# Reordering the small work items beside the levels of a gated linear attention

## What was changed

In the table, selector 2 moves from level (0, 3) to (0, 2), ahead of query 2, and selector 3 now stands ahead of query 3. The logits move from (0, 5) to (1, 4), selector 1 of the coming group from (1, 4) to (1, 5), gate 2 from (1, 6) to (1, 3); gate 0 and key 0 of the coming group change places, and gate 1 and query 1. ScalarE makes the scaled copy of the coming group (X1) after (1, 3) instead of (1, 5). VectorE scales the last value tile ahead of the merge of (1, 0) instead of behind it. The key squares on VectorE stay where they were.

```diff
@@ -545,18 +545,18 @@
 
             BESIDE = {(0, 0): [("r", -1, 2), ("r", -1, 3), ("w", -1, 2)],
                       (0, 1): [("k", 0, 2), ("w", -1, 3), ("kv", -1, 1)],
-                      (0, 2): [("k", 0, 3), ("q", 0, 2)],
-                      (0, 3): [("s", 0, 2), ("q", 0, 3), ("s", 0, 3)],
+                      (0, 2): [("k", 0, 3), ("s", 0, 2), ("q", 0, 2)],
+                      (0, 3): [("s", 0, 3), ("q", 0, 3)],
                       (0, 4): [("f", -1, 1), ("v", 0, 0), ("x", -2, 0)],
-                      (0, 5): [("o", -1, 0), ("l", -2, 0), ("v", 0, 1)],
+                      (0, 5): [("o", -1, 0), ("v", 0, 1)],
                       (0, 6): [("o", -1, 1), ("v", 0, 2), ("t", 1, 0)],
                       (1, 0): [("r", 0, 0), ("v", 0, 3), ("r", 0, 1)],
                       (1, 1): [("w", 0, 0), ("w", 0, 1), ("kv", 0, 0)],
-                      (1, 2): [("k", 1, 0), ("a", 1, 0)],
-                      (1, 3): [("f", 0, 0), ("k", 1, 1)],
-                      (1, 4): [("s", 1, 0), ("q", 1, 0), ("s", 1, 1)],
-                      (1, 5): [("q", 1, 1), ("a", 1, 1)],
-                      (1, 6): [("a", 1, 2), ("a", 1, 3)]}
+                      (1, 2): [("a", 1, 0), ("k", 1, 0)],
+                      (1, 3): [("f", 0, 0), ("k", 1, 1), ("a", 1, 2)],
+                      (1, 4): [("s", 1, 0), ("q", 1, 0), ("l", -2, 0)],
+                      (1, 5): [("a", 1, 1), ("s", 1, 1), ("q", 1, 1)],
+                      (1, 6): [("a", 1, 3)]}
             STEPS = [(g, c, l) for g in range(NG) for c in range(2) for l in range(NL)]
             LEADING = [(kind, 0, n) for kind, n in (("k", 0), ("a", 0), ("k", 1), ("q", 0), ("s", 0), ("q", 1), ("s", 1), ("a", 1), ("a", 2), ("a", 3))]
             TAILING = [("r", NG - 1, 2), ("r", NG - 1, 3), ("w", NG - 1, 2), ("w", NG - 1, 3), ("kv", NG - 1, 1), ("x", NG - 2, 0),
@@ -822,7 +822,7 @@
                         elif (c, l) == (1, 4) and g:
                             act.wait_ge(s.out_root, g)
                             apply(PLAIN[ATTENDED], lambda t: OSUM[:, t, :], lambda t: OSUM[:, t, :]).then_inc(s.normed, 1)
-                        elif (c, l) == (1, 5) and g < NG - 1:
+                        elif (c, l) == (1, 3) and g < NG - 1:
                             if g:
                                 act.wait_ge(s.wo_read, g)
                             apply(PLAIN[COMING], tile_of(g + 1), lambda t: X1[:, (g + 1) % 2, t, :]).then_inc(s.x1_ready, 1)
@@ -983,6 +983,8 @@
                             update(g, c, l, i)
                         if (c, l) == (1, 0) and g:
                             add_residual(v, s, OB[0], (g - 1) % 2, g)
+                        if (c, l) == (1, 0):
+                            scale_values(g, 3)
                         if l < BLOCKS:
                             merge(g, c, l)
                         if (c, l) == (0, 0) and g >= 2:
@@ -997,8 +999,6 @@
                         elif (c, l) == (0, 6):
                             scale_values(g, 1)
                             scale_values(g, 2)
-                        elif (c, l) == (1, 0):
-                            scale_values(g, 3)
                         elif (c, l) == (1, 1):
                             states(g, 0)
                         elif (c, l) == (1, 2) and g:
```

## What the kernel has to compute

```python
x = x + _layernorm(_L0_attn_ref(_layernorm(x), Wq, Wk, Wv, Wa, ba, Wo, gamma, beta))
x = x + _layernorm(_L0_ffn_ref(_layernorm(x), gate_w, w_gate, w_up, w_down, ...))
...
# _L0_attn_ref, 8 heads of 64
xn = layernorm(x) * gamma + beta
q, k, v = heads(xn @ Wq), heads(xn @ Wk), heads(xn @ Wv)
alpha = sigmoid(heads(xn @ Wa + ba))
k = k / maximum(norm(k), 1e-12)
def step(S, inp):
    q_t, k_t, v_t, a_t = inp
    S = a_t[..., None] * S + k_t[..., None] * v_t[..., None, :]
    o_t = einsum('bhji,bhj->bhi', S, q_t)
    return (S, o_t)
return outs @ Wo + residual
```

## Baseline

| what | value |
|---|---|
| time, median of 3 runs | 1450.25 us (1449.38 to 1460.84) |
| the profiled execution | 1452.99 us, span 1451.2 us |
| mean granted TensorE clock | 0.956 |
| busy over the span: PE, DVE, ACT, POOL | 91%, 70%, 57%, 59% |
| PE busy in slices of 1/40 | 1799999999999999999999887699999999999997 |

### One profiled run, no edit

How to read it: one execution, slowest core, us unless ns; L and a number is a source line. 1 busy time by engine, 2 the same in 40 slices (tenths; PEclk the granted TensorE clock), 3 DMA queues, 4 the chain that set the end, 5 groups by cost and what they waited for, 6 DMA issues and landing times. The chain is left out here.

```text
span 1451.2 us, 49271 instructions
## 1 busy us (share of the span) xinstructions
PE 1322.1 (91%) x20656; PEld 1053.2 (73%) x20656; DVE 1010.3 (70%) x2161; ACT 824.5 (57%) x1512; POOL 852.5 (59%) x934
## 2 busy tenths in 40 slices
PE   1799999999999999999999887699999999999997
PEld 0578777877877777787787775467777777777775
DVE  0687787778778777776877886875565656565564
ACT  2455565565565557556556654365566666665564
POOL 2643674574475467456546625466666767676665
PEclk9898999989999999999999987899999999999998
DMA  8000000000000000000000000000000000000000
GB/s 228 7 4 3 3 3 3 3 3 3 4 3 3 3 3 4 3 4 3 3 3 3 3 3 1 1 8 8 9 8 8 7 7 7 7 7 14 7 8 15
DMA packets 17688, 15.56 MB, mean 11 GB/s; under 512 B 2785, under 2 KB 14929, under 8 KB 17489
## 3 DMA queue, kind: packets, MB, share of 16 engines
q1 hardware_dynamic: 17488, 12.65, 3.1%
HBM read 8.45 MB, written 4.19 MB: 9 GB/s over the span
## 5 line engine op out<-in xcount | busy, mean ns | idle before, releaser
L1307 POOL TENSOR_TENSOR HGL<-HG,HGH 128x512 fp32r<-128x512 f32 x224 | 289.6, 1297 | 175.3 <-ACT HGH L1252 172.9
L916 DVE TENSOR_TENSOR Z<-Z,TT 128x512 f32<-128x512 f32 x384 | 272.4, 750 | 89.9 <-PE L L679 79.5
L1343 DVE TENSOR_TENSOR TU<-SG,U 128x512 f32<-128x512 f32 x176 | 119.9, 681 | 146.0 <-PE U L292 80.2
L1259 ACT ACTIVATE SG<-G 128x512 f32<-128x512 f32 x224 | 133.1, 594 | 115.8 <-PE G L292 115.8
L1252 ACT ACTIVATE HGH<-HG 128x512 fp32r<-128x512 f32 x224 | 140.8, 629 | 61.2 <-DVE HG L1347 56.6
L757 ACT ACTIVATE Z<-PJ 128x512 f32<-128x512 f32 x64 | 38.4, 600 | 185.4 <-PE PJ L292 185.4
L853 POOL TENSOR_TENSOR Z<-Z,AL 128x512 f32<-128x512 f32 x64 | 87.9, 1383 | 64.1 <-ACT Z L763 36.4
L1347 DVE TENSOR_TENSOR HG<-TU,C 128x512 f32<-128x512 f32 x176 | 120.9, 687 | 6.1
L290 PE MATMUL PJ<-XH,WL 128*128 128x512 f32 x192 | 100.5, 523 | 26.7 <-PEq L477 17.0
L676 PEld LDWEIGHTS L<-Z 64*64 64x64 f32 x6144 | 102.3, 138 | 22.9 <-DVE Z L916 19.7
L676 PE MATMUL L<-Z 64*64 64x32 f32 x6144 | 113.4, 223 | 2.5 <-DVE Z L916 2.3
(11 more groups left out here) (187 smaller groups left out, 3240.6 us busy)
## 6 DMA issues: line engine op xcount, KB each, us to landing
out<-X SPq DMA_DIRECT2D x16, 256.0 KB, 2.3
GUR<-in_L_ffn_w_gate SPq DMA_DIRECT2D x1, 704.0 KB, 17.7
GUR<-in_L_ffn_w_up SPq DMA_DIRECT2D x1, 704.0 KB, 6.7
WD<-in_L_ffn_w_down SPq DMA_DIRECT2D x1, 704.0 KB, 6.3
X<-in_L_attn_x SPq DMA_DIRECT2D x1, 256.0 KB, 3.1
Z<-in_L_attn_Wq SPq DMA_DIRECT2D x1, 256.0 KB, 3.3
Z<-in_L_attn_Wk SPq DMA_DIRECT2D x1, 256.0 KB, 3.9
Z<-in_L_attn_Wv SPq DMA_DIRECT2D x1, 256.0 KB, 4.2
```

The lines of the kernel that those rows point to most:

```text
L916: nc.vector.tensor_tensor(z, z, run, ALU.mult).then_inc(s.up, 1)
L1259: nc.scalar.activation(SG[0:rows, n % 2, :], G[n % 2][0:rows, :], ACT.Silu).then_inc(s.silu_done, 1)
L1307: nc.gpsimd.tensor_tensor(HGL[0:rows, n % RING, :], HG[0:rows, n % RING, :], HGH[0:rows, n % RING, :].bitcast(F32), ALU.subtract).then_inc ...
L1343: nc.vector.tensor_tensor(TU[:, n % 2, :], SG[:, n % 2, :], U[n % 2][:, :], ALU.mult).then_inc(s.tu_done, 1)
```

## On the chip

Run time went up by 7.8%.

The changed kernel takes 1566.63 us (1564.32 to 1568.64) against 1452.01 us: 1.0777 times as long, interval 1.0728 to 1.0827. It is slower by 7.8%, nearly four times the 30 us that were forecast.

A forecast was written before the change was run, and what follows sets the result against it. The attention stage was taken as bound by TensorE, busy 725.8 of 778 us. New idle of 4.5 us a group less most of the old 2.2 made +2.0, over 15 groups about +30 us: 1480 us, between 1458 and 1500.

The forecast's parts named there:

- the 30 us that were forecast: Whole kernel: net +2.0 us a group, over 15 groups about +30 us.
- direction: Whole kernel: slower by over 1%, chance 0.78; within 1% 0.11; faster by over 1% 0.11.
- a wait of query 1 on gate 1: At (1, 5): query 1 needs gate 1's bank, which ScalarE reads late; PE idles about 2.9 us a group.
- one of selector 3 on the key squares of selector 2: At (0, 3): selector 3's bank is freed by key squares VectorE reads late; PE idles about 1.6 us.
- The old gaps: Attention stage: TensorE idles roughly 2.2 us in each of 16 groups; the moves give most of it back.
- The forecast's sum: Per group: 4.5 us of new idle less most of the old 2.2 us, net +2.0 us.
- The step that makes 4.5 us of new idle time a group: Attention groups: 4.5 us new idle, less what is given back, over 15 groups becomes about +30 us.

The follow-up runs named there:

- both bank waits undone: Changed kernel with selector 1 ahead of gate 1 and selectors 2 and 3 back where they were, other moves kept: 1483.05 us, ratio 1.0205 to the kernel before.

## Afterwards

### Why the time came out so, and the prediction was too low

**The main cause.** The kernel became 114.6 us slower: 61.7 us more idle time of TensorE (PE), and 51.6 us more for the same matmuls at a lower clock. TensorE's projections alternate between two PSUM banks, and each waits until the item two places before it has been read. The change put selector 1 between gate 1 and query 1, so that query 1 needs the bank of gate 1, which ScalarE reads only behind the spread and the placing of the level. This order alone (gate 1, selector 1, query 1, all behind the level), made in the kernel before, took it from 1454.14 to 1536.48 us; PE then waits 56.8 us on the gate, up to 3.9 us at a time. With selector 1 ahead of gate 1 in the changed kernel the time fell from 1566.63 to 1524.78 us; with selectors 2 and 3 put back too, it was 1483.05 us. The shares don't add up. Made alone, the order costs 54 us of idle time and 30 us of slower matmuls; taking the bank wait out of the changed kernel gives back 36.9 us of idle time but only 4.8 us of busy time, since the clock then falls at that place without a wait, and behind the other waits too.

**Right: direction and the two waits.** The forecast named a wait of query 1 on gate 1 of 2.9 us a group, and one of selector 3 on the key squares of selector 2, which free its bank, of 1.6 us. The changed kernel has 42.4 us in 16 waits for the first, 2.7 us each, and 28.7 us in 16 for the second, 1.8 us each. The old gaps of some 2.2 us a group were said to go for the most part: the largest, 11.1 us before the key transposes, is not in the list of waits any more. The forecast's sum has a slip: 4.5 us of new idle time less 2.2 us given back is 2.3 us a group, not 2.0, and 15 times that would have given about 1485 us.

**Wrong: the first missing term, waits on the states.** The prediction had no term for the bank of the state products, which was taken to be read as before. PE's waits on it rose from 2.7 to 20.5 + 9.6 = 30.1 us, about 2 us a group. With it the forecast's sum of idle time, +2.3 us, becomes about +4, and 4.1 us was measured (61.7 us over 15 groups). These waits stay at 30.9 us when both bank waits are undone, and are not gone with gate 2 put back as well (26.5 us). With gate 1, selector 1 and query 1 alone in the new order, in the kernel before, they are already 11.4 us. The trace points to a reason that the forecast left out: selector 1 moved behind the level (1, 5), while VectorE still reads its key squares ahead of its own part of that level. VectorE's waits for selectors rise from 37.4 to 84.9 us, and are 68.3 us with both bank waits undone, where selector 1 still stands behind the level. In one group of that run VectorE waits 3.78 us for it (before, 1.15), and from there to the last state product it takes as long as before (16.6 against 16.5 us). TensorE reaches the place where it needs them 15.0 us after selector 1 instead of 16.8, since the level and gate 2 now lie ahead of selector 1, and waits 1.83 us. This is read from one group and is not shown by an experiment: no run puts selector 1 back ahead of the level, and the moved logits, the scaled copy, the value scaling and the exchange of gate 0 and key 0 were not tried one by one either.

**Wrong: the second and larger missing term, the clock.** The step that makes 4.5 us of new idle time a group, less what is given back, into some 30 us of kernel time priced a wait at its own length, and slower matmuls at nothing. In the changed kernel the same matmuls take 51.6 us longer, 3.4 us a group, at a mean granted clock of 0.909 instead of 0.956 (1.00 is 2.4 GHz, 0.50 is 1.2 GHz). In one group it stands at 0.50 for about 7 us from the end of the long wait on, and for about 13 us from soon behind the wait on the states at (0, 2) on, with the wait on the key squares at (0, 3) inside. That the idle time has a part in the low clock was tested by filling most of the long wait with repeated projections: the clock rose from 0.909 to 0.926, the low stretch there shrank from about 7 to 3.5 us, and about 31 us of added work cost 13 us of PE busy time. It did not make the kernel faster (1564.48 us): busy time rose by 13.0 us, and the idle time fell by 16.9 us only. Nor is the clock tied to one wait: with the wait on the gate gone, PE busy time fell by 4.8 us only, and the clock stood at 0.60 and 0.55 at the same place with PE busy for 2.00 of 2.00 us. What else makes it fall is open.

The Trainium skill, page "TensorE: Matmul & The Clock Gate", section "A second HAM failure mode: psum-queue depth-cycling", tells of a kernel in which TensorE idles briefly and often between groups of matmuls while it cycles through PSUM banks, and in which the clock swings between its levels. By that, the trace agrees: both levels are seen in every group of the changed kernel, and the matmuls lose 51.6 us where 61.7 us of idle time were added. The kernel before shows that waits aren't the whole of it: around 450 us its clock falls to 0.50 with PE busy for 2.00 of 2.00 us in that slice and the two before it.

```profile
446.00:448.00 2.00, 2.00 (x73) 1.96 (x66) 2.00 (x5) 1.10 (x3) 1.85 (x3) 1.00 0.00 0
448.00:450.00 2.00, 2.00 (x35) 1.52 (x38) 0.80 (x3) 1.26 (x4) 0.01 (x1) 0.91 0.03 8
450.00:452.00 2.00, 2.00 (x60) 1.74 (x52) 1.61 (x2) 1.99 (x5) 1.06 (x1) 0.50 0.00 0
```

**What stays open.** 25 us remain with both bank waits undone (1483.05 against 1458.10 us). The idle time there is that of before (132.2 against 129.1 us); the rest is PE busy time at a clock of 0.937, with the idle time gathered in fewer, longer waits. Which of the other moves does this wasn't found: putting gate 2 back gave an inconclusive time, and selector 1's place behind the level, which the trace points to, was not tried by itself.

### What to carry to other kernels

When work items share a short ring of buffers, moving one item changes who waits for whose reader two places on: write down, for each item, which engine frees its buffer and what that engine does first. Write down too which engine reads the moved item next: if its own order was left as it was, it waits in the old place, as VectorE does here for selector 1 (37.4 us of waits for selectors before, 84.9 us after). And where an engine's clock falls in or behind its waits, price a long wait above its length: one new order of three items here cost 54 us of idle time and 30 us of slower matmuls. Where idle time can't be avoided, the runs here give a hint, no proof, that several short waits cost less than the same time in few long ones.

### What the runs showed of the hardware

- In the changed kernel the granted clock goes to 0.50 at the end of a wait of TensorE of 3.5 us, and stays for about 7 us though PE is busy again after 505.76; a 512-column matmul takes 0.63 us there and 0.40 us at 1.00.
- The clock also falls with TensorE busy: to 0.50 in the kernel before (450 to 452 us, busy 2.00 of 2.00 us), and to 0.60 and 0.55 in the changed kernel without the wait on the gate (480 to 484 us, busy all of it).
- The same idle time can go with different clocks: 129.1 us idle at 0.956 in the kernel before, 132.2 us at 0.937 with both bank waits undone.
- Work put into a wait was free here: 135 matmuls more left the time at 1564.48 us against 1566.63 us.
